# Later places for the output steps of attention, and unrolled gathers without a copied index column in the expert stage of a transformer kernel

**Profiler page.** One profiled execution on the slowest core, in us unless ns is written; L12 is line 12 of the kernel. 1 busy time (PEld: TensorE's weight loads), 2 busy tenths in 40 slices (PEclk: granted clock), 3 DMA queues, 4 the chain that ended last, 5 costly groups with the idle time before them and its releaser, 6 DMA issues. The chain is left out here.

```text
span 1187.9 us, 17843 instructions
## 1 busy us (share of the span) xinstructions
PE 899.7 (76%) x5320; PEld 586.8 (49%) x5321; DVE 642.5 (54%) x1546; ACT 454.7 (38%) x1036; POOL 441.1 (37%) x672
## 2 busy tenths in 40 slices
PE   7839999999621588889824563798889945999996
PEld 4513334343310466666612331455656434899995
DVE  3547887775128544444424462887767325444344
ACT  1305775667301323333301110266446504544442
POOL 3923553535300255555547731233223206400000
PEclk9956999999765699999966776599989866999999
DMA  5887554620154144444744655956563228000000
GB/s 174 252 158 128 94 112 90 116 59 30 64 245 109 28 122 138 137 135 122 134 159 138 195 186 175 156 103 131 128 114 97 70 76 276 18 18 1 18 18 18
DMA packets 103315, 134.82 MB, mean 114 GB/s; under 512 B 30064, under 2 KB 69360, under 8 KB 103024
## 3 DMA queue, kind: packets, MB, share of 16 engines
q1 hardware_dynamic: 93360, 102.16, 33.9%
q0 software_dynamic: 7680, 20.98, 7.0%
q10 hardware_dynamic: 2208, 10.86, 2.9%
HBM read 84.67 MB, written 44.30 MB: 109 GB/s over the span
## 5 line engine op out<-in xcount | busy, mean ns | idle before, releaser
L766 ACT ACTIVATE a_pt<-a_pST 128x512 f32<-128x512 f32 (+3 forms) x512 | 232.6, 519 | 139.2 <-PE a_pST L602 135.2
L602 PE MATMUL a_pST<-a_q,a_k 50*128 50x512 f32 (+4 forms) x512 | 165.8, 439 | 12.0 <-ACT a_pt L766 11.7
L797 DVE TENSOR_REDUCE a_mx<-a_pS 128x2 f32<-128x1024 f32 x128 | 153.9, 1221 | 32.6 <-PE a_pS L586 32.2
L602 PEld LDWEIGHTS a_pST<-a_q,a_k 50*128 50x128 f32 (+1 forms) x512 | 81.7, 195 | 108.1 <-ACT a_pt L766 84.0
L790 DVE CUSTOM_DVE_ANT_0 a_pS<-a_pS,a_hide 128x128 f32<-128x128 f32 (+3 forms) x256 | 118.2, 520 | 22.1 <-PE a_pS L579 20.9
L934 POOL TENSOR_SCALAR_AFFINE_SELECT a_pt<-a_pt 128x512 f32<-128x512 f32 x128 | 82.5, 645 | 113.6 <-ACT a_pt L766 109.3
L1297 POOL DMA_INDIRECT e_xin<-x,e_cur x96 | 94.2, 981 | 75.7 <-POOL e_cur L1294 48.9
L1733 DVE TENSOR_TENSOR f_h_low<-f_h,f_h_high 128x512 fp32r<-128x512 f32 x64 | 52.2, 817 | 98.2 <-ACT f_h_high L1680 98.2
L579 PE MATMUL a_pS<-a_k,a_q 96*128 96x128 f32 (+3 forms) x256 | 82.2, 362 | 27.9 <-DMA a_vr<-v 27.4
L619 PE MATMUL a_pO<-a_pt,a_v 128*32 128x512 f32 (+3 forms) x1024 | 99.5, 461 | 0.6 <-POOL a_pt L934 0.4
L1228 PE MATMUL e_pG<-moe_gate_up,e_xT 128*128 x384 | 83.2, 341 | 4.1 <-DVE e_xT L1277 3.6
(11 more groups left out here) (190 smaller groups left out, 1634.2 us busy)
## 6 DMA issues: line engine op xcount, KB each, us to landing
expert_rows<-e_yout SPq DMA_DIRECT2D x24, 512.0 KB
a_q<-q_parts SPq DMA_DIRECT2D x64, 128.0 KB, 3.9
a_k<-k_parts SPq DMA_DIRECT2D x64, 128.0 KB, 4.1
moe_gate_up<-gate_up ACTq DMA_DIRECT2D x1, 6144.0 KB, 20.2
a_q<-q_parts SPq DMA_DIRECT2D x64, 64.0 KB, 4.1
a_k<-k_parts SPq DMA_DIRECT2D x64, 64.0 KB, 4.1
a_vr<-v SPq DMA_DIRECT2D x32, 128.0 KB, 4.3
a_x<-x SPq DMA_DIRECT2D x8, 512.0 KB, 5.2
```

The costliest lines, as they stand in the source:

```text
L602: pe.matmul(pST[n % 3][:, lo:T], ks[r][rows, p, c * P:(c + 1) * P], qs[r][rows, 2 * u + p if causal else p, lo:T], start=True, stop=True). ...
L766: act.activation(pt[c][:, j, lo:T], pST[n % 3][:, lo:T], ACT.Exp, scale=SCALE).then_inc(s_exp, 1)
L797: dve.tensor_reduce(mx[i % 2][:, :, p * KC + c], bank("rows", i, k)[:, :].rearrange("p (u t) -> p u t", u=2), AX.X, ALU.max).then_inc(s_mx, 1)
```

**Old kernel.**

- time, median of 3 runs: 1196.84 us (1181.31 to 1198.99)
- profiled execution: 1189.59 us, span 1187.9 us
- busy share PE / DVE / ACT / POOL: 76% / 54% / 38% / 37%
- mean granted TensorE clock: 0.86
- expert stage, first to last gather starts: 403.4 to 590.4 us

**Reference program.**

```python
# N = 2048 tokens, D = 256, all fp32
x = layernorm(x + attn0(x))   # 16 heads of 16; rope; softmax over ALL keys, then causal zeroing
x = layernorm(x + ffn0(x))    # 32 experts, top 4 per token, INTER = 96:
                              #   gate_up = x @ Wgu[e]; h = u * silu(g); y += weight * (h @ Wdown[e])
x = layernorm(x + attn1(x))   # 16 heads of 16; causal mask before softmax
x = layernorm(x + ffn1(x))    # 8 experts, the 2 with the largest summed logits, DFF = 1024, gelu

def _L0_ffn_ref(hidden_states, gate, gate_up_proj, down_proj):
    router_logits = jnp.einsum('TD,DE->TE', x, gate)
    routing_weights = jax.nn.softmax(router_logits.astype(jnp.float32), axis=-1)
    top_k_weights, top_k_indices = jax.lax.top_k(routing_weights, TOP_K)
    ...
    gate_up = jnp.einsum('TD,EDF->TEF', x, gate_up_proj)
    g, u = jnp.split(gate_up, 2, axis=-1)
    gated = u * jax.nn.silu(g)
    next_states = jnp.einsum('TEF,EFD->TED', gated, down_proj)
    next_states = (next_states * router_weights[..., None]).sum(axis=1)
```

**Modification.** In attend_out the places of products, output, residual, statistics, root, result, turn, turned, router and logits move to later steps on every engine, the ring of PSUM banks follows, and the stores of a batch's result on the sync queue move one or two groups later. The steps left after the last group run in an order that interleaves the last two batches. In experts GpSimd's loop is unrolled over all 96 tiles; each gather takes its indices from its column of token directly, and the copy to cur, the wait for it and two semaphores go.

```diff
@@ attend_out
-            return [(a // AROUND - 1 - n, a % AROUND + n * AROUND) for n in range(2) if a // AROUND - 1 - n >= 0]
+            return [(a // AROUND - 1 - n, a % AROUND + n * AROUND) for n in range(2) if 0 <= a // AROUND - 1 - n < B]
...
@@ sync
-                if s == 0 and b > 0:
+                if s == 1 and b > 0:
+                    x_store(b - 1)
+                if s == 2 and b > 0:
                     xT_store(b - 1)
...
                 if s == 3 and b >= 0:
-                    x_store(b)
                     x_load(b + 1)
             o_move(GROUPS - 1)
-            xT_store(B - 2)
+            x_store(B - 2)
             inverses_out(B - 1)
             inverses_in(B - 1)
+            xT_store(B - 2)
             x_store(B - 1)
...
@@ tensor
-                if q == 10:
+                if q == (12 if causal else 11):
                     output(b, 0)
-                if q == (11 if causal else 10):
+                if q == (13 if causal else 11):
                     output(b, 1)
-                if q == 15:
+                if q == (18 if causal else 17):
                     turn(b, 0)
-                if q == (16 if causal else 15):
+                if q == (19 if causal else 17):
                     turn(b, 1)
-                if q == 17:
+                if q == 21:
                     router(b)
...
-            for b, first in ((B - 2, AROUND), (B - 1, 0)):
-                for q in range(first, 18):
+            for c in range(AROUND + 6):
+                for b, q in before(GROUPS, c):
                     behind(b, q)
...
@@ vector
-                if q == 9:
+                if q == (11 if causal else 10):
                     products(b)
-                if q == 10:
+                if q == (12 if causal else 11):
                     residual(b, 0)
-                if q == (11 if causal else 10):
+                if q == (13 if causal else 11):
                     residual(b, 1)
-                if q == 12:
+                if q == (14 if causal else 12):
                     nm.stats(dve, b, 0)
-                if q == 14:
+                if q == (17 if causal else 15):
                     result(b)
-                if q == 17:
+                if q == 21:
                     logits_out(b)
...
@@ gpsimd
-                if q == 13:
+                if q == (15 if causal else 13):
                     nm.root(pool, b, 0)
...
@@ experts
-        cur = m.sb("cur", [P, UN], U32)
...
-            def step(k, n):
-                if not isinstance(k, int):
-                    pool.wait_ge(s_tx, k - UN + 1)
-                pool.tensor_copy(cur[:, n:n + 1], token[:, bass.ds(k, 1)]).then_inc(s_cur, 1)
-                pool.wait_ge(s_cur, k + 1)
-                pool.sem_inc(s_go, 1)
+            for k in range(SLOT_TILES):
+                n = k % UN
+                wait(pool, s_tx, k - UN + 1)
                 pool.indirect_dma_start(out=xin[:, n, :], out_offset=None, in_=x,
-                                        in_offset=bass.IndirectOffsetOnAxis(ap=cur[:, n:n + 1], axis=0)).then_inc(s_in[n], 16)
-
-            steps(pool, step, 0)
+                                        in_offset=bass.IndirectOffsetOnAxis(ap=token[:, k:k + 1], axis=0)).then_inc(s_in[n], 16)
```

More of the change, by code:

```diff
@@ L433, in behind_fills @@
             if causal:
[L434 to L438, removed]
+                if q in (12, 13):
+                    fills(("y", b, q - 12), nm.s_r, b * BT + 2 * (q - 11))
+                elif q in (18, 19):
+                    fills(("t", b, q - 18), s_xT, b * DC + q - 17)
+            elif q == 11:
                 fills(("y", b), nm.s_r, b * BT + BT)
-            elif q == 15:
+            elif q == 17:
                 fills(("t", b), s_xT, b * DC + DC)
-            if q == 17:
+            if q == 21:
                 fills(("l", b), s_lc, b + 1)
@@ L938, in _ @@
                         behind(b, q)
-            for q in range(18):
-                behind(B - 1, q)
+            for c in range(AROUND + 6):
+                for b, q in before(GROUPS, c):
+                    behind(b, q)
 C_IDENT = 0
@@ L1158, in experts @@
         s_in = [m.sem(f"rows_in{n}") for n in range(UN)]
-        s_cur = m.sem("tokens_copied")
-        s_go = m.sem("copy_waited")
         s_out = [m.sem(f"rows_stored{g}") for g in range(2)]
```

**Predicted.** The prediction took GpSimd's gathers to bound the expert stage before the change and TensorE after it. From 1192 us it took 35 for the expert stage and 5 for attention, giving 1152 us, range 1134 to 1176.

**Outcome.** Change in run time: -3.5%.

| | before | after |
|---|---|---|
| time, median | 1196.51 us (1181.31 to 1198.99, 4 runs) | 1145.01 us (1143.49 to 1153.21, 4 runs) |
| ratio of the two | | 0.9647, 95% interval 0.9605 to 0.9689 |
| profiled execution | 1189.59 us, span 1187.9 us | 1146.40 us, span 1144.4 us |
| busy share PE / DVE / ACT / POOL | 76% / 54% / 38% / 37% | 77% / 56% / 40% / 37% |
| first row transpose to last down matmul (expert stretch) | 406.5 to 600.3 us: 193.8 us | 401.5 to 561.4 us: 159.9 us |

The kernel became faster by 3.5% (3.1 to 4.0%). The ratio leaves disturbed runs out, so it differs from that of the two medians (0.957). 19 later runs of the kernel before have a median of 1188.24 us, and 1145.01 over that is 0.964. 0.0353 of 1196.5 us is 42 us.

A forecast was written before the change was run, and what follows sets the result against it.

The forecast's parts named there:

- GpSimd's gathers set the pace of the expert stage, and a pitch of 1.25 us without copies moves the limit to TensorE: Expert stage: gathers every 1.96 us make its 188 us; at 1.25 us they take 120, and TensorE needs 136.
- The change takes away copy, wait and the loop's address arithmetic: GpSimd's expert stage: removing these three brings gather starts from 1.96 us apart to 1.25 us.
- The expert stage falls from 188 to about 153 us: Expert stage: 96 TensorE tiles in 136 us plus 17 us allowed, so 35 us won.
- The allowance of 17 us: Expert stage: time added for the low-clock ramp, five loop turns, and tiles waiting on DVE and ScalarE or transfers.
- The late places win 5 us in the two attention stages: Both attention stages: of roughly 13 us of mid-stage TensorE waits, 5 us counted as won.
- The two long waits at the stage ends: Last batch of each attention stage: TensorE waits of 10.6 and 9.0 us stay, with nothing left to hide behind.
- The strongest way to the other side: TensorE's steady pitch is near 1.9 us; time stays about 1187 or slips to 1200; within 2% 0.11, slower 0.01.
- The sum: Whole kernel: 1192 us less 35 for the expert stage and 5 for attention gives 1152 us.

**Why the prediction was right, and where a step of it missed.**

The main cause: before each of the 96 gathers of the expert stage, GpSimd copied the tile's token column, waited for its own copy and raised a semaphore. These three steps together put 0.19 us of copy and 0.79 us of idle time before the gather; a gather that follows another gather has only 0.30 us idle before it. With the gather itself (0.98 and 0.95 us) that is a pitch of 1.96 us with copies and 1.25 us without, and TensorE, which can take a tile every 1.42 us, had to run at 1.96. With the expert stage's change alone the stretch from the first row transpose to the last down matmul fell from 193.8 to 160.3 us and the whole from 1188.2 to 1152.4 us. Both changes together took 1145.0 us, at a ratio of 0.9647 (0.9605 to 0.9689) to the kernel before.

- **GpSimd's gathers set the pace of the expert stage, and a pitch of 1.25 us without copies moves the limit to TensorE.** Right. In the kernel after, GpSimd gathers 1.25 us apart until the 16 buffers are full, and from then on each gather waits for a transpose of TensorE, 1.42 us apart. The 1.25 us had been read from gathers of the combine stage. Those take their indices from a copied column too, with one copy for 16 gathers. What they showed is the pitch of a gather with no copy just before it.
- **The change takes away copy, wait and the loop's address arithmetic.** The third of these was worth nothing. Unrolled with the copies kept, the kernel took 1190.8 us beside 1188.2, with gathers 1.96 us apart as in the loop. With the loop kept and one copy for eight tiles, gathers were 1.25 us apart inside the loop and the kernel took 1160.0 us. The trace of the kernel before showed it already: 32 of the 64 gathers of its combine stage lie in a loop, and most of them start 1.25 to 1.27 us apart.
- **Left open: whether the 0.79 us belong to the wait for the copy or to the semaphore increment behind it.** Every kernel that kept the copies kept the increment behind the wait as well. In the combine stage GpSimd copies and waits without it. GpSimd's timeline there, in the kernel before, first in straight-line code and then in the loop:

```profile
625.44 0.21 POOL L1381 COPY c_cur<-moe_slots 128x16 uint32<-128x16 uint32 x1
625.92 0.98 POOL L1388 DMA_INDIRECT c_y<-expert_rows,c_cur  x1 [0.27 <-POOL c_cur L1381]
...
670.52 0.20 POOL L1381 COPY c_cur<-moe_slots 128x16 uint32<-128x16 uint32 x1
671.50 1.10 POOL L1388 DMA_INDIRECT c_y<-expert_rows,c_cur  x1 [0.77 <-POOL c_cur L1381]
```

  At the first place only the wait for the copy stands between copy and gather, and the idle time is 0.27 us. At the second, in a loop, another wait stands there as well, and it is 0.77 us. The loop alone does not explain the difference, as in the expert stage the idle time was 0.79 us in the loop and unrolled. All six profiled executions have these two values. So some 0.5 us of the 0.79 may belong to the increment, or to any second step between copy and gather, and not to the copy. By estimate, copies kept with 0.27 us behind them would have given 0.98 + 0.19 + 0.27 = 1.44 us, about TensorE's 1.42. No run took the increment away alone.
- **The expert stage falls from 188 to about 153 us, 96 tiles at 1.41 and 17 us for ramp, loop turns and waits.** Right in size: counted as the same stretch it fell by 33.9 us, where 35 was said. Part of that is luck. The allowance of 17 us was too small, since 159.9 less 136 is 24 us, but the stretch before was longer than the 188 us of gathers too, at 193.8, and the two shortfalls nearly cancel. Most of the 24 us are TensorE's loop turns. In the steady part, 16 tiles take 25.75 us (gathers at 484.81 and 510.56 us), where tiles between turns are 1.44 us apart on average, so a turn costs 25.75 - 16 x 1.44 = 2.7 us, and there are five in the loop. This is TensorE's timeline of the kernel after at one turn:

```profile
478.56 0.38 PE L1220 MATMUL e_pX<-e_ident,e_xin 128*128 128x128 f32 x2
479.04 0.91 PE L1228 MATMUL e_pG<-moe_gate_up,e_xT 128*128 x4
481.28 0.31 PE L1239 MATMUL e_pH<-e_ident,e_h 128*96 128x128 f32 x1 [1.33 <-DVE e_h L1281]
481.51 0.69 PE L1243 MATMUL e_pY<-moe_down,e_hT 96*128 x2
482.04 0.38 PE L1220 MATMUL e_pX<-e_ident,e_xin 128*128 128x128 f32 x2
```

  The next transposes come 3.5 us after the last ones instead of 1.42. What part of a turn is TensorE's own branch and what part the other engines' turns was not separated.
- **The late places win 5 us in the two attention stages.** This is the step that missed, as a size. By themselves they measured a ratio of 0.9990 (0.9946 to 1.0035), at most 6 us less and possibly nothing. In the traces the waits went away as forecast: TensorE's waits for late maxima before the output matmuls fell from 13.6 to 3.9 us, and DVE's for the inverses from 31.8 to 12.8 us. The two long waits at the stage ends, which were said to stay, fell too, from 10.6 and 9.0 to 8.7 and 4.9 us, though the stretch behind the causal stage stayed at 47.2 us. The first attention stage kept 3.8 to 5.6 us of all this. The causal stage won 4.5 us up to its last two groups and lost 4.5 us in those two: nearly the same matmuls (105 and 102) took 24.01 us of TensorE's time instead of 18.45, at a granted clock of 0.64 instead of 0.85. A sum of waits does not foresee that. The clock's two levels are 1.2 and 2.4 GHz, so a mean of 0.64 says that it stood at the lower one for most of that stretch. What brought it there is not settled. It went with the late places in two profiled executions out of two (0.64 and 0.63) and with none of four with the old ones (0.85, 1.00, 0.86, 0.87). Over whole runs the mean granted clock was 0.851 in ten runs with the late places alone and 0.860 in 19 runs of the kernel before, but also 0.856 in ten runs with the old places and the unrolled loop. In the traces of the kernels before and after, TensorE was busier ahead of those groups with the late places: 166.47 us of 202.5, or 82%, beside 164.14 of 207.0, or 79%.
- **The strongest way to the other side, that TensorE's short pitch is only a burst.** Did not come. The short pitch held from 409.6 us to the end of the stage between loop turns, at a granted clock of 0.98 over the stretch.
- **The sum.** The whole change came to 42 us by the ratio, where 40 was said, for about the reasons given: 34 us from the expert stretch, 6 from the first attention stage in the profiled executions, nothing from the causal one, and the rest in small differences of the other stages, none over 2.6 us.

**What to carry to other kernels.**

When an engine writes a small operand for its own next instruction and waits for it, price the group by the pitch of that instruction in the trace and not by the busy time of the copy. Here 0.19 us of copy, with the wait and the semaphore increment behind it, cost 0.71 us per gather, and it set the time of the stage only because GpSimd was its pace setter. Look at each step between the copy and its user, and try them one by one: the same trace has such a pair with 0.27 us of idle time instead of 0.79. Batch the copies or name the source directly, and leave the loop alone unless the trace shows that it costs something: here it cost GpSimd nothing. After such a change look at once for the next limit, here TensorE's loop turns of 2.7 us, and check the granted clock behind any stretch that was made denser before counting removed waits as time.

**What the runs showed of the hardware that was not expected.**

- GpSimd's loop cost nothing visible beside its gathers. With a copy before every gather they started 1.96 us apart both in the loop, with a register address and a register wait per tile, and in straight-line code. Between copies they started 1.25 us apart in the loop as in straight-line code; a loop with a register wait per tile and no copy was not run.
- The idle time between a copy and the gather that waits for it did not depend on the size of the copy: 0.79 us with one column or eight in the expert stage. It went with the steps between them: 0.79 us with a wait and a semaphore increment, 0.77 us with two waits, 0.27 us with one wait alone.
- Some 10 us of removed waits of TensorE in the attention stages turned into at most 6 us of time. In the causal stage they turned into none, with a lower granted clock at its end (0.64 instead of 0.85 over 25 us).
